# Row sums of the image on VectorE instead of GpSimd, with new instruction tables

## What was changed

The job "pairs", two additions of one part of XT to another, goes from GpSimd to VectorE, with the same operands and the same semaphore. VectorE's second convolution run is cut in two (CONV_STEPS): a copy and four taps, then "pairs0", then the other four taps, then "pairs1". All five order tables and the table of PSUM banks are new. On the SyncE queue gate_out0 now stands ahead of parts8 and gate_in0 ahead of shift2.

```diff
@@ -88,6 +88,7 @@
 
 
 D_RUNS = (((0, 3), (3, 5)), ((11, 19), (19, 27)))
+CONV_STEPS = ((0, 0, 8), (1, 0, 4), (1, 4, 8))
@@ -114,37 +115,37 @@
 
 
 PE_ORDER = table("""
-    conv0 gate_w0 conv1 conv2 conv3 conv4 query0 values0 conv5 key0 pool0 rest0 pool1 pool2 key1 rest1 pool3 values1 values2 block0 bias0 rank0 query1
-    logits0 logits1 index0 logits2 rest2 key2 chosen0 rest3 keys0 query2 query3 fold_b0 rest4 maxima0 key3 rest5 values3 maxima1 rest6 maxima2 fold_q0
-    rest7 maxima3 fold_v0 maxima4 turn0 fold_t0 maxima5 maxima6 maxima7 cscores0 maxima8 scores0 turn1 scores1 attend0 scores2 attend1 scores3 cscores1
...
+    conv0 gate_w0 conv1 conv2 conv3 conv4 key0 conv5 query0 pool0 pool1 rest0 values0 pool2 pool3 bias0 query1 key1 block0 key2 query2 rest1 rank0 fill1
+    logits0 rest2 index0 logits1 chosen0 rest3 keys0 key3 fold_b0 rest4 logits2 fold_q0 rest5 fold_v0 query3 maxima0 values1 values2 maxima1 fold_t0
+    maxima2 rest6 maxima3 values3 maxima4 rest7 maxima5 turn0 maxima6 maxima7 cscores0 cscores1 turn1 scores0 cscores2 scores1 attend0 scores2 maxima8
+    attend1 scores3 cscores3 scores4 attend2 maxima9 scores5 attend3 scores6 attend4 scores7 attend5 scores8 weights0 attend6 scores9 attend7 scores10
...
 DVE_ORDER = table("""
-    conv0 conv1 means0 block0 rank0 bias0 centre0 index0 logits0 chosen0 logits1 keys0 logits2 fold_b0 gate_shift0 maxima0 gate_norm0 maxima1 maxima2
...
+    conv0 conv1 pairs0 conv2 pairs1 means0 bias0 block0 rank0 centre0 index0 logits0 chosen0 logits1 keys0 fold_b0 logits2 gate_shift0 maxima0 gate_norm0
+    maxima1 maxima2 maxima3 maxima4 turn0 maxima5 maxima6 maxima7 cshift0 turn1 cshift1 cgate0 maxima8 cgate1 maxima9 cshift2 cshift3 spread0 cgate2
+    maxima10 mixed0 cgate3 shares0 mixed1 maxima11 turn2 maxima12 maxima13 project0 maxima14 maxima15 spread1 turn3 mixed2 shares1 project1 spread2 mixed3
...
 POOL_ORDER = table("""
-    setup0 pairs0 pairs1 features0 normalized0 normalized1 taps0 taps1 taps2 taps3 taps4 taps5 taps6 taps7 normalized2 normalized3 window0 window1 window2
-    rows0 window3 rows1 second0 second1 second2 second3 second4 second5 second6 second7""")
+    setup0 features0 normalized0 normalized1 taps0 taps1 normalized2 normalized3 taps2 taps3 window0 taps4 taps5 taps6 taps7 window1 window2 rows0 window3
+    rows1 second0 second1 second2 second3 second4 second5 second6 second7""")
 SP_ORDER = table("""
-    ident0 image0 image1 weights0 masks0 row0 masks1 masks2 masks3 late_weights0 parts0 parts2 parts3 parts4 parts5 parts6 parts7 parts8 shift0 parts9
-    parts10 shift1 parts11 taps0 gate_out0 shift2 gate_in0 shift3 store0 store1""")
+    ident0 image0 image1 weights0 masks0 row0 masks1 masks2 masks3 late_weights0 parts0 parts2 parts3 parts4 parts5 parts6 parts7 gate_out0 parts8 shift0
+    parts9 parts10 shift1 parts11 taps0 gate_in0 shift2 shift3 store0 store1""")
...
@@ -464,11 +465,6 @@
                     g.tensor_copy(n1rep[:], bc(v(V_N1B), [128, QT])).then_inc(sem("rows_set"), 1)
                     for u in range(2):
                         g.tensor_copy(bqrep[:, u, :], bc(v(V_BQ + u), [128, 3])).then_inc(sem("rows_set"), 1)
-                if kind == "pairs":
-                    pool.wait_ge(sem(f"image_loaded{n}"), 16)
-                    lo, hi = ((0, HALF_CHUNKS), (HALF_CHUNKS, CHUNKS))[n]
-                    x4 = XT[0:CHUNK, C * lo:C * hi].rearrange("p (y j c) -> p y j c", j=BLOCK // 2, c=C)
-                    g.tensor_tensor(x4[:, :, 1, :], x4[:, :, 1, :], x4[:, :, 2, :], ALU.add).then_inc(sem("row_pairs"), 1)
                 if kind == "features":
 
                     pool.wait_ge(sem("feat_d"), 4)
@@ -1017,27 +1013,35 @@
             for kind, n in DVE_ORDER:
                 b0 = BANK.get((kind, n))
                 if kind == "conv":
-                    runs = D_RUNS[n]
-                    dve.wait_ge(sem("c1"), 1)
-                    dve.wait_ge(sem(f"x_loaded{n}"), 16)
-                    for r, run in enumerate(runs):
-                        ve.tensor_scalar(rows_of(run), XQ[:, run[0]:run[1], 0:FS], c1[:, 9:10], v(V_POSB), ALU.mult, ALU.add).then_inc(sem(f"pos{n}{r}"), 1)
-                    for k, t in enumerate(SIDE_TAPS):
-                        dy, dx = TAPS[t]
+                    run_of, first, last = CONV_STEPS[n]
+                    runs = D_RUNS[run_of]
+                    if first == 0:
+                        dve.wait_ge(sem("c1"), 1)
+                        dve.wait_ge(sem(f"x_loaded{run_of}"), 16)
+                        for r, run in enumerate(runs):
+                            ve.tensor_scalar(rows_of(run), XQ[:, run[0]:run[1], 0:FS], c1[:, 9:10], v(V_POSB), ALU.mult, ALU.add).then_inc(sem(f"pos{run_of}{r}"), 1)
+                    for k in range(first, last):
+                        dy, dx = TAPS[SIDE_TAPS[k]]
                         for r, (lo, hi) in enumerate(runs):
                             ro, co = max(0, -dy - lo), max(0, -dx)
                             dst = rows_of((lo, hi))[:, ro:, co:]
-                            dve.wait_ge(sem(f"pos{n}{r}"), k + 1)
-                            ve.scalar_tensor_tensor(out=dst, in0=XQ[:, lo + ro + dy:hi + dy, co + dx:FS + dx], scalar=v(V_POSF + t), in1=dst, op0=ALU.mult, op1=ALU.add).then_inc(sem(f"pos{n}{r}"), 1)
-                    for r in range(len(runs)):
-                        dve.wait_ge(sem(f"pos{n}{r}"), 9)
-                    lo, hi = PAD + runs[0][0], PAD + runs[-1][1]
-                    edge = ve.tensor_copy(FP[:, lo:hi, 0:PAD], bc(FP[:, lo:hi, PAD:PAD + 1], [128, hi - lo, PAD]))
-                    if lo > PAD:
-                        edge.then_inc(sem("feat_d"), 2)
-                    else:
-                        link(edge)
-                        ve.tensor_copy(FP[:, 0:PAD, :], bc(FP[:, PAD:PAD + 1, :], [128, PAD, KS])).then_inc(sem("feat_d"), 2)
+                            dve.wait_ge(sem(f"pos{run_of}{r}"), k + 1)
+                            ve.scalar_tensor_tensor(out=dst, in0=XQ[:, lo + ro + dy:hi + dy, co + dx:FS + dx], scalar=v(V_POSF + SIDE_TAPS[k]), in1=dst, op0=ALU.mult, op1=ALU.add).then_inc(sem(f"pos{run_of}{r}"), 1)
+                    if last == len(SIDE_TAPS):
+                        for r in range(len(runs)):
+                            dve.wait_ge(sem(f"pos{run_of}{r}"), 9)
+                        lo, hi = PAD + runs[0][0], PAD + runs[-1][1]
+                        edge = ve.tensor_copy(FP[:, lo:hi, 0:PAD], bc(FP[:, lo:hi, PAD:PAD + 1], [128, hi - lo, PAD]))
+                        if lo > PAD:
+                            edge.then_inc(sem("feat_d"), 2)
+                        else:
+                            link(edge)
+                            ve.tensor_copy(FP[:, 0:PAD, :], bc(FP[:, PAD:PAD + 1, :], [128, PAD, KS])).then_inc(sem("feat_d"), 2)
+                if kind == "pairs":
+                    dve.wait_ge(sem(f"image_loaded{n}"), 16)
+                    lo, hi = ((0, HALF_CHUNKS), (HALF_CHUNKS, CHUNKS))[n]
+                    x4 = XT[0:CHUNK, C * lo:C * hi].rearrange("p (y j c) -> p y j c", j=BLOCK // 2, c=C)
+                    ve.tensor_tensor(x4[:, :, 1, :], x4[:, :, 1, :], x4[:, :, 2, :], ALU.add).then_inc(sem("row_pairs"), 1)
                 if kind == "means":
 
                     dve.wait_ge(sem("pool_done"), len(POOLED))
```

More of the change, by code:

```diff
@@ L116 @@
 PE_ORDER = table("""
-    conv0 gate_w0 conv1 conv2 conv3 conv4 query0 values0 conv5 key0 pool0 rest0 pool1 pool2 key1 rest1 pool3 values1 values2 block0 bias0 rank0 query1
-    logits0 logits1 index0 logits2 rest2 key2 chosen0 rest3 keys0 query2 query3 fold_b0 rest4 maxima0 key3 rest5 values3 maxima1 rest6 maxima2 fold_q0
-    rest7 maxima3 fold_v0 maxima4 turn0 fold_t0 maxima5 maxima6 maxima7 cscores0 maxima8 scores0 turn1 scores1 attend0 scores2 attend1 scores3 cscores1
-    attend2 scores4 attend3 maxima9 attend4 scores5 scores6 scores7 maxima10 attend5 scores8 weights0 attend6 maxima11 attend7 scores9 mixed0 turn2
@@ L121 @@
[L121 to L124, removed]
@@ L125 @@
-    hidden3 products1 products2 products3 products4 products5 products6 products7 norm0 norm1 variance0 variance1""")
-ACT_ORDER = table("""
[L127 to L132, removed]
+    conv0 gate_w0 conv1 conv2 conv3 conv4 key0 conv5 query0 pool0 pool1 rest0 values0 pool2 pool3 bias0 query1 key1 block0 key2 query2 rest1 rank0 fill1
@@ new lines @@
+    logits0 rest2 index0 logits1 chosen0 rest3 keys0 key3 fold_b0 rest4 logits2 fold_q0 rest5 fold_v0 query3 maxima0 values1 values2 maxima1 fold_t0
+    maxima2 rest6 maxima3 values3 maxima4 rest7 maxima5 turn0 maxima6 maxima7 cscores0 cscores1 turn1 scores0 cscores2 scores1 attend0 scores2 maxima8
+    attend1 scores3 cscores3 scores4 attend2 maxima9 scores5 attend3 scores6 attend4 scores7 attend5 scores8 weights0 attend6 scores9 attend7 scores10
+    weights1 attend8 maxima10 mixed0 scores11 mixed1 scores12 maxima11 attend9 project0 attend10 scores13 turn2 scores14 maxima12 maxima13 attend11
@@ new lines @@
```

(27 more changed lines are left out.)

## What the kernel has to compute

```python
pos = depthwise_conv3x3(x, pos_w)                 # x is (2, 128, 56, 56)
x = x + pos + pos_b
feat = transpose(x, (0, 2, 3, 1)); Q = feat.reshape(B, 56 * 56, 128)
blk = feat in blocks of 8 x 8 pixels, mean of each block           # 49 rows
scores = lin(gelu(lin(blk, s1)), s2); idx = top_k(scores, 4)
K_sel = blk[idx]
y_cmp = mha(Q, blk, blk, ...0)                    # 49 keys
y_sel = mha(Q, K_sel, K_sel, ...1)                # 4 keys
y_win = attention of each pixel over its 7 x 7 window, edge padded
g = softmax(lin(layernorm(Q), g_w, g_b))
y = g[0] * y_cmp + g[1] * y_sel + g[2] * y_win + Q
t = depthwise_conv3x3(lin(y, pin_w)); x1, x2 = split(t)
out = layernorm(y + lin(gelu(x1) * x2, pout_w))
```

## The kernel as it stood

| what | value |
|---|---|
| time, median of 3 runs | 137.25 us (137.12 to 138.48) |
| the profiled execution's own time | 136.77 us |
| its span, slowest core (core 5) | 134.9 us |
| spans of cores 0 to 7 | 133.5, 131.6, 129.2, 118.4, 123.7, 134.9, 118.9, 129.4 us |
| core 5 busy: PE, DVE, ACT, POOL | 113.5, 82.7, 68.4, 53.4 us |
| granted TensorE clock of core 5 at 20 to 25 us, 25 to 30 us | 0.50, 0.58 |
| the same of core 3 | 1.00, 1.00 |
| granted TensorE clock of core 5 at 80 to 90 us, 90 to 100 us | 0.83, 0.70 |
| PE busy on core 5, core 3, from 70 to 80 us | 6.26, 9.42 us |
| VectorE, one tap of 248 elements of FP | 468 ns |
| VectorE, sum of 441 elements from PSUM and c (L1046) | 618 ns |
| return of the gate row, Gb, 423.5 KB, issue to landing | 5.5 us |
| tap weights, XT from in_dwr, 1152 KB, issue to landing | 12.6 us |

### Profiler output for the unedited kernel

The page is one execution under the profiler, slowest core; times in us unless marked ns, Lnnn a source line. Parts: engine busy times, 40 slices in busy tenths (PEclk is TensorE's granted clock), DMA queues, the critical chain, the costliest instruction groups (busy, mean ns, idle before and its releaser), DMA issues. The chain is left out here.

```text
span 134.9 us, 2671 instructions; the slowest of 8 cores (118.4 to 134.9 us)
## 1 busy us (share of the span) xinstructions
PE 113.5 (84%) x940; PEld 82.2 (61%) x940; DVE 82.7 (61%) x200; ACT 68.4 (51%) x144; POOL 53.4 (40%) x102
## 2 busy tenths in 40 slices
PE   6897459999999987987999539997999799998950
PEld 2496159877856554544666425565787679996510
DVE  0699930025949979899892101998132899996123
ACT  2754508337698840745655126785580341526370
POOL 8902990000000000060500799999306943577200
PEclk9999985569999999999999995999559999999999
DMA  3999999991155353432668007000000000000003
GB/s 87 227 221 249 268 178 173 195 187 45 37 148 159 75 157 96 106 80 58 41 71 247 2 5 126 4 0 7 2 0 5 0 0 0 0 0 0 0 0 119
DMA packets 12004, 11.38 MB, mean 84 GB/s; under 512 B 6264, under 2 KB 11000, under 8 KB 11752
## 3 DMA queue, kind: packets, MB, share of 16 engines
q1 hardware_dynamic: 10840, 9.93, 34.9%
q10 hardware_dynamic: 1152, 1.30, 3.9%
HBM read 6.65 MB, written 0.40 MB: 52 GB/s over the span
## 5 line engine op out<-in xcount | busy, mean ns | idle before, releaser
L490 POOL TENSOR_TENSOR Pn<-Ex,rg 121x392 f32<-121x392 f32 (+1 forms) x14 | 7.1, 542 | 42.2 <-DVE rg L1164 42.2
L952 ACT ACTIVATE P<-banks 126x480 f32<-126x480 f32 (+5 forms) x32 | 14.0, 452 | 16.6 <-PE banks L774 15.5
L1208 DVE SCALAR_TENSOR_TENSOR AC<-banks,XQ,AC 128x336 f32<-128x336 f32 (+5 forms) x32 | 16.9, 604 | 1.4 <-ACT AC L968 1.4
L813 PEld LDWEIGHTS banks<-D,WT 128*128 128x128 f32 x96 | 15.9, 189 | 1.8 <-issue 1.8
L813 PE MATMUL banks<-D,WT 128*128 128x224 f32 (+1 forms) x96 | 16.3, 329 | 0.7 <-POOL D L545 0.7
L880 ACT ACTIVATE pk<-banks,XQ 128x232 bf16<-128x232 f32 (+3 forms) x24 | 11.8, 541 | 9.9 <-PE banks L644 9.2
L774 PE MATMUL banks<-Q,K 128*128 128x120 bf16 (+5 forms) x128 | 10.5, 207 | 5.4 <-DMA Q<-nT 4.9
L1121 DVE TENSOR_REDUCE wn<-banks 128x4 f32<-128x784 f32 (+2 forms) x16 | 13.7, 885 | 1.7 <-PE banks L756 1.7
L774 PEld LDWEIGHTS banks<-Q,K 128*128 128x128 bf16 x128 | 6.5, 99 | 10.3 <-DMA Q<-nT 5.6
L627 PE MATMUL banks<-cst,XT 112*128 112x84 f32 (+1 forms) x42 | 8.7, 393 | 3.4 <-POOL XT L471 3.4
L627 PEld LDWEIGHTS banks<-cst,XT 112*128 112x128 f32 x42 | 8.8, 310 | 4.4 <-issue 4.2
(11 more groups left out here) (195 smaller groups left out, 226.7 us busy)
## 6 DMA issues: line engine op xcount, KB each, us to landing
K<-pk SPq DMA_DIRECT2D x16, 122.5 KB, 2.4
XT<-in_dwr SPq DMA_DIRECT2D x1, 1152.0 KB, 12.6
Q<-pk SPq DMA_DIRECT2D x16, 58.0 KB, 2.1
XT<-in_xt SPq DMA_DIRECT2D x1, 896.0 KB, 8.1
K<-in_cmask SPq DMA_DIRECT2D x3, 245.0 KB, 12.3
XT<-in_xt SPq DMA_DIRECT2D x1, 672.0 KB, 10.1
W<-in_wts SPq DMA_DIRECT2D x1, 672.0 KB, 12.9
K<-pk SPq DMA_DIRECT2D x6, 96.2 KB, 2.4
```

The costliest lines, as they stand in the source:

```text
L490: g.tensor_tensor(dst, src, by, ALU.mult).then_inc(sem("c_norm"), 1)
L813: last = mm(o(C, zn, zn * at0).rearrange("p (r x) -> p r x", x=OUT), WT[:, dx, part, C * grp:C * (grp + 1)], D[h][:, part, :, dx:dx + OUT] ...
L952: a(P[n % 4][0:keys, 0:m], bank(BANK["scores", n], keys, m), ACT.Exp, scale=SCALE).then_inc(sem("w_exp"), 1)
L1208: ve.scalar_tensor_tensor(out=dst, in0=src, scalar=v(V_DW + 9 * grp + t), in1=dst, op0=ALU.mult, op1=ALU.add).then_inc(sem(f"side_taps{grp ...
```

## On the chip

New time over old: 0.945, so faster.

The changed kernel took 130.46 us (median of 4 runs, 130.28 to 132.67) against 137.38 us for the kernel before (137.12 to 138.48): a ratio of 0.945, 95% interval 0.937 to 0.953, or 6.9 us less. The two profiled executions took 136.77 us and 130.39 us, with slowest cores of 134.9 and 127.4 us. In a part of the executions the cores of a die run slower, whatever the kernel: of the four runs each with the move alone and with the pause further down one was undisturbed, 129.78 and 127.67 us, against 135.78 to 137.55 us for the undisturbed ones of the kernel before, so these two stand without an interval and with the range of all their runs.

What follows compares the result with a forecast made beforehand. The slowest core sets the time, held by slow GpSimd row sums and TensorE's low clock after them. From 137.25 us, 8 us early plus a little later, about 1 us taken back, gave about 129 us, range 122 to 135.5.

Steps and rivals of the forecast that it cites:

- What bounds the stage: Block-mean stage on slow cores: GpSimd's row sums take 6.42 us, TensorE idles 3.39 us, then runs at clock 0.50 to 0.58.
- the hold-up between VectorE and GpSimd: Early stage: GpSimd's long addition runs beside VectorE's taps, suggesting each holds up the other; 6.42 against 1.31 and 1.35 us.
- The price of the additions: Row sums on VectorE: about 0.6 us each, 1.2 us in all, halves ready near 14.7 and 18.5 us.
- Means at 21 to 23 us on all cores: Block means reach VectorE then, TensorE mostly keeping its clock; 7 to 8 us gained at that point.
- The sum: Whole kernel: 137.25 - 8 = about 129 us, with a little gained later and about 1 us taken back.
- a little gained later: Later stages: a small unsized gain from the later clock drop, added to the 8 us early.
- what is given back: About 1 us lost to VectorE's added work and chance clock drops on the slowest of eight cores.
- The strongest way to the other side: Gate's return ahead of third band's shift rows: 9 us wait, second half-clock stretch, 139 us; slower had chance 0.08.

## Looking back

### Why the prediction was right

**The main cause.** In the kernel before, GpSimd's first row-sum addition (112 x 512) was held up on five of eight cores until VectorE's convolution run ended, and took 5.5 to 6.0 us, against 1.35 to 1.63 us on the other three. TensorE ran dry behind it for 2.0 to 3.4 us and did the block-mean matmuls at 1.2 GHz (clock 0.50), so the means came at 29 to 30.5 us and the slowest core was one of these five. With only the two additions moved to VectorE the kernel took 131.17 us against 137.36 us. With only the new tables it took 137.36 us, ratio 1.000 (0.993 to 1.007). With the additions left on GpSimd and VectorE pausing once for the first it took 130.63 us, with the means at 21.6 to 22.3 us and a clock of 1.00 from 10 to 30 us on all cores. As far as these runs resolve it, all of the gain lies in that hold-up.

**What bounds the stage: right.** The prediction put the late means of the slow cores down to the slow addition and the low clock after it, and took the whole gap between the slowest and the fastest core (134.9 and 118.4 us) only as a bound for the gain. Of that gap of 16.5 us, 7.6 us are there when the means arrive; the rest opens later, between the first scores and the first products. It named the hold-up between VectorE and GpSimd as a suggestion; the pause showed it.

**The price of the additions: right.** 0.6 us each was forecast, 0.68 and 0.55 us were measured, ready on the slowest core at 14.6 and 18.5 us as forecast (14.7 and 18.5).

**Means at 21 to 23 us on all cores: right, they came even a little earlier.** They came at 19.7 to 21.9 us, and from 15 to 25 us the clock was 1.00 on seven cores; on the last it was 0.69 from 15 to 20 us and 0.96 after that.

**The sum: right for the move, luck for the tables.** It was 8 us of gain, with about 1 us given back set against a little gained later, for 129 us; the gain was 6.9 us, for 130.46 us. For the move the mechanism holds: with the additions moved and the old tables kept, the first scores start 6.9 us earlier in the median (46.4 against 53.3 us) and the kernel takes 6.2 us less. The mis-sized term is what is given back. It was put at 1 us, for VectorE's added work and chance drops of the clock. In the trace the changed kernel's first scores start 1.9 us later than before in the median (55.2 against 53.3 us), although its means are 8.7 us earlier: TensorE waits 2.2 to 8.7 us there for the first shift rows, and on seven cores its clock is 0.59 to 0.84 from 50 to 60 us. Behind that the new tables win it back, with 40.9 us from first scores to first products against 47.0 us. Neither the loss nor the gain is in the sum. They cancel: with the new tables and the additions on GpSimd the first scores come 6.3 us later than before and the time is the same, 137.36 us. That the forecast came so near rests on this.

**The strongest way to the other side: wrong place, the size by luck.** The prediction feared 9 us of waiting for the shift rows of the third band, behind the return of the gate row, and a second stretch at half clock, for 139 us. No core waited for the third band's rows. The wait was 8.7 us at the most, but it came at the first band, behind the store of the gate row, which the new SyncE table puts two entries ahead of those shift rows. With that store moved behind them the wait was 0 to 3.0 us and the kernel took 127.44 us. The prediction did not weigh this store of 3.3 KB; what counts is the 10 us in which what stands behind it doesn't arrive. The kernel before waited for shift rows behind the same store too, up to 4.55 us for the third band, and the 3.74 us that the prediction read there fit it: these rows released TensorE at 79.81 us, and the store was done at 79.83 us. So the changed kernel exchanged one wait for another, and a wait of the size that was feared did not make it slower.

### What to carry to other kernels

When one instruction takes 5.5 us on some cores and 1.35 us on others, look at what the neighbouring engine issues meanwhile and whether the long one ends with that engine's run. A short GpSimd operation that TensorE waits for should not stand beside a long train of VectorE instructions that read two SBUF tensors: move it, or let VectorE pause for about 1 us. A small store with scattered elements is priced by how long it holds up the queue, so put it behind the transfer that an engine will wait for.

### What the runs showed of the hardware

- GpSimd's addition was held up by a train of VectorE tap instructions of 0.47 us each, one behind the other, for about eleven or twelve of them, and not for one. Where it got in early, VectorE paid instead: a tap of 1.5 us in place of 0.47 on core 3 of the kernel before. There the additions that started at 10.9 to 11.5 us got in and those from 11.9 us on were held. With the new tables one that started at 11.85 us got in and one at 11.79 us was held, both about 1.5 us after the first tap, so the start alone doesn't decide it, and what does stays open.
- A store of 3.3 KB, 847 single elements of 4 bytes, took 12.8 us with the store behind the first shift rows (issued at 47.38 us on core 7, the transfer that waits for it released at 60.16 us) and 16.7 us on core 5 of the kernel before (63.17 to 79.83 us), where 1152 KB of weights stood ahead of it. In the changed kernel shift rows issued 1.9 us after this store released TensorE 10.7 us after their own issue.
- In the kernel before TensorE's granted clock was 0.50 from 20 to 25 us on the five cores where it had been idle for 2.0 to 3.4 us just before 18.5 us. It also fell on one core with a quick addition, to 0.66. A lower clock goes with a longer span in one execution of the changed kernel, 118.8 us at a mean of 0.990 and 127.4 us at 0.958, but 6.1 of these 8.6 us are the longer wait for the first shift rows (2.58 and 8.68 us).
